# A perceiver layer on one core: the blocks of every engine put in another order, and the PSUM rooms assigned anew

## The edit

No block's arithmetic, shape or data type changes. The order in which PE, DVE, ACT and POOL issue the blocks is another one, in the first turns, in the steady turn and in the last turns. 20-odd blocks get other PSUM banks. The waits follow the new order. The four exponentials of cross attention count one common semaphore in place of four. Two groups of matmuls whose output nobody reads (`kept_warm`, four in the first turns, two in the last) are gone. Output tiles are stored in another order. The diff is cut; the parts on ACT and POOL, most of DVE and the middle of the last turns are moves of the same kind.

```diff
@@ -91,17 +91,17 @@
 FIRST, LAST = 2, 7
 ROOM = {
     "probs0": 2, "scores0": 4, "probs1": 0, "scores1": 2, "probs2": 1, "scores2": 6,
-    "probs3": 2, "scores3": 2, "values_of": 5, "sums": 4, "spread": 0, "cross_out": 1,
-    "h_t0": 1, "qkv0": 1, "q_t0": 4, "k_t0": 5, "self0": 4, "self_of0": 5,
-    "o_t0": 0, "self_probs0": 1, "self_out0": 0, "h_t1": 0, "qkv1": 0, "q_t1": 3,
-    "k_t1": 2, "self1": 2, "self_of1": 6, "o_t1": 6, "self_probs1": 0, "self_out1": 3,
-    "xf_t": 0, "logits": 0, "perm_t": 4, "sel0": 7, "sel1": 1, "xn_t": 6,
+    "probs3": 2, "scores3": 2, "values_of": 5, "sums": 4, "spread": 0, "cross_out": 3,
+    "h_t0": 1, "qkv0": 1, "q_t0": 5, "k_t0": 4, "self0": 4, "self_of0": 4,
+    "o_t0": 0, "self_probs0": 2, "self_out0": 0, "h_t1": 0, "qkv1": 0, "q_t1": 2,
+    "k_t1": 3, "self1": 2, "self_of1": 6, "o_t1": 6, "self_probs1": 1, "self_out1": 3,
+    "xf_t": 0, "logits": 0, "perm_t": 4, "sel0": 7, "sel1": 1, "xn_t": 0,
     "queries": 0, "keys0": 6, "keys1": 7, "values0": 6, "values1": 1, "max0": 0,
-    "max1": 4, "max2": 2, "max3": 2, "nm_t": 5, "fold": 0, "f1A0": 6,
-    "f1A1": 1, "f1A2": 0, "f1A3": 1, "f2A0": 6, "f2A1": 4, "f2A2": 6,
-    "f2A3": 4, "out0": 2, "out1": 6, "out2": 5, "out3": 2, "f1B0": 2,
-    "f1B1": 7, "f1B2": 7, "f1B3": 7, "f2B0": 0, "f2B1": 2, "f2B2": 4,
-    "f2B3": 6, "out4": 5, "out5": 0, "out6": 1, "out7": 3,
+    "max1": 4, "max2": 2, "max3": 2, "nm_t": 2, "fold": 2, "f1A0": 7,
+    "f1A1": 5, "f1A2": 3, "f1A3": 7, "f2A0": 2, "f2A1": 2, "f2A2": 4,
+    "f2A3": 6, "out0": 1, "out1": 6, "out2": 5, "out3": 3, "f1B0": 7,
+    "f1B1": 2, "f1B2": 5, "f1B3": 6, "f2B0": 0, "f2B1": 2, "f2B2": 4,
+    "f2B3": 6, "out4": 4, "out5": 6, "out6": 0, "out7": 4,
 }
 
...
@@ -1543,33 +1552,35 @@
                 cosines(1)
                 dve.wait_ge(S["s_sq1"], 8)
                 qk_sums(1)
-                dve.wait_ge(S["e_f2_mm"], 3)
-                slots_out_v(2)
+                dve.wait_ge(S["e_f2_mm"], 2)
+                slots_out_v(1)
                 dve.wait_ge(S["s_rotc1"], 8)
                 dve.wait_ge(S["s_rots1"], 8)
                 rotated(1)
                 dve.wait_ge(S["s_rot1"], 8)
                 dve.wait_ge(S["s_rn1"], 16)
                 q_scaled(1)
+                dve.wait_ge(S["h_rs1"], 24)
+                values_spread(1)
                 k_scaled(1)
                 dve.wait_ge(S["s_qkT_mm1"], 15)
                 q_masked(1)
+                slots_out_v(2)
+                dve.wait_ge(S["s_lg_mm"], 7)
+                with_ties()
                 slots_out_v(3)
-                with_ties()
-                dve.wait_ge(S["h_rs1"], 24)
-                values_spread(1)
-                dve.wait_ge(S["e_cp_v"], 4)
-                slots_to_rows(0, 1)
                 dve.wait_ge(S["s_perm"], 19)
                 best_logit()
-                slots_to_rows(0, 0)
+                dve.wait_ge(S["e_cp_v"], 4)
+                slots_to_rows(0, 3)
+                slots_to_rows(0, 1)
+                dve.wait_ge(S["s_pv_mm1"], 8)
+                sums_inverted(1)
                 dve.wait_ge(S["s_perm"], 20)
                 chosen(6)
-                dve.wait_ge(S["s_pv_mm1"], 8)
-                sums_inverted(1)
                 dve.wait_ge(S["s_o21"], 15)
                 averaged(1)
-                slots_to_rows(0, 3)
+                slots_to_rows(0, 0)
                 slots_to_rows(0, 2)
...
@@ -1964,9 +1968,6 @@
                 pe.wait_ge(S["w_q"], 16)
                 pe.wait_ge(S["k_xnT"], 1)
                 queries()
-                pe.wait_ge(S["k_xnT"], 1)
-                pe.wait_ge(S["w_csth"], 16)
-                kept_warm("keys0", 4)
                 pe.wait_ge(S["k_ctx_lo"], 1)
                 keys(0)
                 keys(1)
@@ -1974,113 +1975,116 @@
                 pe.wait_ge(S["k_khi"], 1)
                 max_scores(2)
                 max_scores(0)
-                pe.wait_ge(S["k_xn"], 2)
-                turn_xn()
+                pe.wait_ge(S["xv_parts"], 1)
+                pe.wait_ge(S["k_klo0"], 1)
+                values(0)
                 pe.wait_ge(S["k_khi"], 2)
                 pe.wait_ge(S["k_nmax2"], 1)
                 max_scores(3)
                 max_scores(1)
-                pe.wait_ge(S["xv_parts"], 1)
+                pe.wait_ge(S["k_xn"], 2)
+                turn_xn()
+                values(1)
                 pe.wait_ge(S["k_xnT"], 2)
-                values(0)
-                pe.wait_ge(S["k_nmax0"], 1)
-                values(1)
+                queries()
                 pe.wait_ge(S["w_csth"], 16)
                 pe.wait_ge(S["k_nmparts"], 2)
                 turn_maxima()
-                queries()
                 pe.wait_ge(S["k_nm"], 1)
+                pe.wait_ge(S["k_qlo"], 1)
+                scores(0)
+                pe.wait_ge(S["k_klo1"], 1)
                 scores(1)
-                scores(0)
-                pe.wait_ge(S["k_vx0"], 1)
                 scores(2)
-                pe.wait_ge(S["c_probs1"], 1)
-                scores(3)
-                pe.wait_ge(S["c_probs0"], 1)
+                pe.wait_ge(S["c_probs"], 1)
                 cross_values(0, False)
                 cross_values(0, True)
+                pe.wait_ge(S["c_probs"], 2)
                 cross_values(1, False)
+                scores(3)
                 cross_values(1, True)
+                pe.wait_ge(S["c_probs"], 3)
+                cross_values(2, False)
+                cross_values(2, True)
+                pe.wait_ge(S["c_probs"], 4)
+                cross_values(3, False)
+                cross_values(3, True)
+                fold()
                 pe.wait_ge(S["k_ctx_lo"], 2)
-                pe.wait_ge(S["c_probs2"], 1)
                 keys(0)
-                cross_values(2, True)
-                cross_values(2, False)
-                pe.wait_ge(S["c_probs3"], 1)
-                cross_values(3, True)
-                cross_values(3, False)
+                keys(1)
                 pe.wait_ge(S["k_khi"], 3)
                 pe.wait_ge(S["k_qrest"], 2)
                 max_scores(0)
-                keys(1)
-                pe.wait_ge(S["k_nmax0"], 2)
-                fold()
                 pe.wait_ge(S["k_khi"], 4)
                 max_scores(3)
-                pe.wait_ge(S["c_scaled"], 2)
                 max_scores(1)
-                values(1)
+                pe.wait_ge(S["k_klo0"], 2)
+                values(0)
                 pe.wait_ge(S["k_nmax3"], 2)
                 max_scores(2)
                 pe.wait_ge(S["c_dz"], 1)
                 cross_spread()
-                values(0)
+                values(1)
...
@@ PE, last_turns @@
                 self_qkv(1)
+                pe.wait_ge(S["s_x3"], 7)
+                contract(0, 1)
+                pe.wait_ge(S["e_re"], 3)
+                pe.wait_ge(S["s_pbd"], 6)
                 contract(0, 2)
-                pe.wait_ge(S["s_xf"], 7)
-                pe.wait_ge(S["s_raw1"], 8)
-                turn_xf()
                 pe.wait_ge(S["e_re"], 4)
                 contract(0, 3)
+                pe.wait_ge(S["s_qk1"], 15)
+                pe.wait_ge(S["e_cp_a"], 2)
+                turn_q(1)
+                turn_xf()
+                pe.wait_ge(S["s_qk1"], 16)
+                turn_k(1)
                 pe.wait_ge(S["s_xfT"], 7)
                 logits()
-                pe.wait_ge(S["s_qk1"], 15)
-                turn_q(1)
-                pe.wait_ge(S["s_qk1"], 16)
-                turn_k(1)
-                pe.wait_ge(S["e_cp_a"], 3)
-                select(0)
                 pe.wait_ge(S["s_qbd1"], 8)
                 pe.wait_ge(S["s_qkT1"], 8)
                 self_scores(1)
-                pe.wait_ge(S["e_cp_a"], 3)
-                pe.wait_ge(S["e_cp_v"], 3)
-                kept_warm("self_of1", 2)
+                pe.wait_ge(S["e_cp_v"], 4)
+                select(0)
                 pe.wait_ge(S["s_probs1"], 8)
-                pe.wait_ge(S["s_vbd1"], 8)
                 self_values(1)
                 select(1)
                 pe.wait_ge(S["s_o21"], 16)
...
@@ PE, turn @@
                     turn_maxima()
                 if t2 is not None:
                     pe.wait_ge(S["w_o"], 16)
+                    passed(pe, "s_x3", t2 - 1)
                     pe.wait_ge(S["c_y"], t2 + 1)
-                    pe.wait_ge(S["k_vx1"], t2 + 2)
                     cross_out()
                 if t3 is not None:
                     pe.wait_ge(S["h_second"], t3 + 1)
@@ -2318,10 +2318,11 @@
                 if t1 is not None:
                     pe.wait_ge(S["k_nm"], t1 + 1)
                     pe.wait_ge(S["k_qlo"], t1 + 1)
-                    scores(0)
-                    scores(1)
                     pe.wait_ge(S["k_vx0"], t1 + 1)
                     scores(2)
+                    scores(0)
+                    pe.wait_ge(S["c_x2"], t1)
+                    scores(1)
                 if t3 is not None:
...
```

(172 more changed lines are left out.)

807 lines of the change are left out of this document (374 added, 433 removed).

## The computation

```python
x = x + cross_attn(layernorm(x), ctx, Wq, Wk, Wv, Wo, lambdas)  # 8 heads, each the difference of two softmaxes
x = x + (self_attn_local(self_attn_global(...)) of layernorm(x)) # two causal attentions with rope, 16 heads of 16
x = x + ffn(layernorm(x), controller, f1, f2, bias)
# ffn: each of 64 slots picks, in every group of 16 tokens, the token with the largest logit,
# logits = grouped @ controller; perm = (logits == max); sel = tokens picked by perm
# inner = relu(sel @ f1 + bias); inter = inner @ f2; out = inter scattered back by perm
```

## Baseline

| | us |
|---|---|
| device time, median of 3 | 315.94 (314.82 to 316.93) |
| the profiled execution | 317.37, span 315.5 |
| PE busy | 297.1 (94%), 4494 matmuls |
| DVE busy | 217.9 (69%) |
| ACT busy | 171.8 (54%) |
| POOL busy | 90.3 (29%) |
| chain that ended last | PE 79%, DVE 16%, issue 2% |

### Profiler output for the unedited kernel

The page is one execution under the profiler, slowest core; times in us unless marked ns, Lnnn a source line. Parts: engine busy times, 40 slices in busy tenths (PEclk is TensorE's granted clock), DMA queues, the critical chain, the costliest instruction groups (busy, mean ns, idle before and its releaser), DMA issues.

```text
span 315.5 us, 10227 instructions
## 1 busy us (share of the span) xinstructions
PE 297.1 (94%) x4494; PEld 239.5 (76%) x4496; DVE 217.9 (69%) x458; ACT 171.8 (54%) x432; POOL 90.3 (29%) x152
## 2 busy tenths in 40 slices
PE   7899999999999999999999999999999999679936
PEld 7688778778777878788878787878797775357826
DVE  1865946956993899389848984986396777972262
ACT  3435476477547665866585569364945748223100
POOL 3724040332061316131612253030213204018100
PEclk9999999999999999999999999999999999969987
DMA  7999420020002000200020000000072000001002
GB/s 231 336 405 383 145 70 3 2 70 2 0 2 69 3 2 2 68 2 2 2 69 2 2 3 0 3 2 2 2 244 92 5 2 2 0 2 50 23 0 69
DMA packets 14331, 18.71 MB, mean 59 GB/s; under 512 B 1104, under 2 KB 13904, under 8 KB 14032
## 3 DMA queue, kind: packets, MB, share of 16 engines
q1 hardware_dynamic: 14288, 18.08, 17.1%
HBM read 17.02 MB, written 1.05 MB: 57 GB/s over the span
## 4 chain that ended last, share of the span: by engine, by line
PE 79%; DVE 16%; issue 2%; ACT 1%; POOL 0%; DVEq 0%; POOLq 0%
PE bank L1765 13%; PE bank L1843 9%; PE bank L1828 8%; PE bank L1773 5%; PE bank L1783 5%; PE bank L1759 5%; DVE sel_room L1238 4%; PE bank L1949 4%; PE bank L1889 4%; PE bank L1927 4%; PE bank L1878 4%; DVE nmax L1137 3%; PE bank L1804 3%; PE bank L1821 3%; PE bank L1915 3%; PE bank L1938 2%
## 5 line engine op out<-in xcount | busy, mean ns | idle before, releaser
L1137 DVE TENSOR_REDUCE nmax<-bank 128x4 f32<-128x1024 f32 x32 | 37.7, 1218 | 3.6 <-PE bank L1804 3.5
L357 POOL TENSOR_TENSOR rot_s<-raw,cst 128x160 f32<-128x160 f32 x32 | 18.9, 616 | 45.1 <-ACT raw L562 45.1
L371 POOL TENSOR_TENSOR ctx_lo<-f_w,ctx_hi 128x256 fp32r<-128x256 f32 x32 | 22.6, 739 | 26.6 <-ACT ctx_hi L538 26.6
L394 POOL TENSOR_TENSOR room<-room 128x256 f32<-128x256 f32 x8 | 5.8, 729 | 76.1 <-ACT room L520 56.5
L514 ACT ACTIVATE probs<-bank 128x1024 f32<-128x1024 f32 x24 | 24.0, 1028 | 1.1 <-PE bank L1843 1.0
L1765 PE MATMUL bank<-qkv_w,hn_t 128*128 128x384 f32 x64 | 23.7, 498 | 0.0
L1828 PE MATMUL bank<-q_hi,k_hi 64*128 64x256 f32 x128 | 20.6, 319 | 0.0
L364 POOL TENSOR_TENSOR q_lo<-room,cst 128x256 fp32r<-128x256 f32 x32 | 18.6, 613 | 4.3 <-DVE room L1122 4.3
L1200 DVE TENSOR_TENSOR q_bd<-bank,cst 128x1024 f32<-128x1024 f32 x16 | 19.2, 1219 | 0.8 <-PE bank L1759 0.6
L1783 PE MATMUL bank<-xv_hi,ctx_hi 128*128 128x256 f32 x64 | 19.3, 302 | 0.0
L1173 DVE TENSOR_TENSOR rot_c<-raw,cst 128x320 f32<-128x320 f32 x16 | 8.3, 531 | 15.8 <-ACT raw L562 15.7
(11 more groups left out here) (163 smaller groups left out, 838.7 us busy)
## 6 DMA issues: line engine op xcount, KB each, us to landing
f_w<-in_ctx_t SPq DMA_DIRECT2D x16, 256.0 KB, 3.2
f_room<-in_f SPq DMA_DIRECT2D x1, 4096.0 KB, 17.2
f_w<-in_f SPq DMA_DIRECT2D x1, 2560.0 KB, 11.3
f_w<-in_f SPq DMA_DIRECT2D x1, 1536.0 KB, 11.4
out<-x_all SPq DMA_DIRECT2D x8, 128.0 KB, 1.7
x_all<-in_x SPq DMA_DIRECT2D x1, 896.0 KB, 8.4
csth<-in_const_h SPq DMA_DIRECT2D x1, 672.0 KB, 6.3
sel_room<-in_lqkv SPq DMA_DIRECT2D x1, 384.0 KB, 6.8
```

Source lines behind the costliest of these rows:

```text
L357: last = g.tensor_tensor(rot_s[l][:, :, to], src[:, :, fr], sin, ALU.mult)
L371: last = g.tensor_tensor(ctx_lo[:, c, s], ctx_s[:, c, s], ctx_hi[:, c, s].bitcast(F32), ALU.subtract)
L1137: v.tensor_reduce(nmax[:, 4 * i:4 * i + 4], two_banks(f"max{i}").rearrange("p v (a s) -> p (v a) s", a=2), AX, ALU.max, negate=True).then_ ...
```

## Expected

The prediction took PE to bound the kernel, busy 31.86 of 32 us in a steady stretch. Its terms, -1.2 - 0.4 + 1.0 - 0.3 = -0.9 us, led from 315.9 to 315.0 us, range 311.5 to 319.0 us.

## On the chip

New time over old: 1.0039, so close to no change.

The kernel after takes 318.51 us in the median of 22 runs (315.82 to 321.17), the kernel before 317.12 us in 22 runs beside it. The ratio is 1.0039, 95% interval 1.002 to 1.0058: slower by 0.4%, against a forecast of 0.3% faster. The profiled execution has a span of 316.9 us; the one of before had 315.5 us.

What follows compares the result with a forecast made beforehand.

Steps and rivals of the forecast that it cites:

- Filling TensorE's gap at the start with values saves 1.2 us: Start: values of the first half fill PE's 1.24 us wait for the first row maximum, -1.2 us.
- Half of the four warming matmuls is saved, 0.4 us: Start: the warming matmuls go, 0.81 us of chain for three; half taken as context may lag, -0.4 us.
- The end of the first turns loses 1.0 us to the later row maxima: End of first turns: second tile's row maxima start behind both key blocks, with less PE work covering them, +1.0 us.
- The steady turns have 0.14 us each to give back, 0.3 us in all at best: Five steady turns: PE busy 31.86 of 32 us, so little to give back, -0.3 us at best.
- The last turns gain and lose nothing: End: slot rearrangements on DVE still precede the first scatter, which still starts at about half clock, 0 us.
- The way to the slower side: Steady turns: waits, 5 x 0.5 us; last turns: earlier clock fall, 1 us; 319 us. Chance of over 1% slower: 0.23.

Runs made afterwards that it cites:

- a seventh kernel: Kernel after, with spread values in VectorE's idle time and the second tile's queries behind the transpose of the maxima: 318.20 us, ratio 1.0025.

## Review

### Why the prediction was wrong

The measured result was 318.51 against 317.12 us, slower by 0.4%; the prediction had a gain of 0.9 us: 0.6 at the start, 0.3 in the steady turns, nothing at the end. Each tile has one small matmul on TensorE that transposes its row maxima, and these eight transposes serve as marks in all traces. Up to the second of them the change loses 1.6 us, in the five steady turns up to the seventh it gains 1.4 us, and from the seventh to the eighth, where the pipeline begins to drain, it loses another 1.6 us. Behind the eighth it is 0.4 us shorter.

The kernel is slower because these two losses together outweigh the gain. For the second of them the main cause was shown by an experiment: it is the place of one block on VectorE. Two operations that spread the values of the second attention layer (1.03 us) had been placed between a row maximum and the scaled and masked queries that TensorE waits for. With these two operations moved to a place where VectorE stood idle, and nothing else changed, the stretch in question fell by 1.13 us, from 30.69 to 29.56 us (29.10 us before). The kernel then took 316.92 us, a ratio of 0.9996 to the kernel before (0.9972 to 1.0019), so within the noise no loss is left. The fall of the ratio, from 1.0039, is worth 1.4 us, somewhat more than the 1.13 us of the stretch; the scatter of the times is large enough for that. What stays is 0.46 us of this stretch and the 1.6 us at the start, against which the steady turns' 1.4 us stand. No single block was shown to be the cause of the loss at the start.

- **Filling TensorE's gap at the start with values saves 1.2 us.** This step failed. The 1.24 us were the length of the row maximum on VectorE; TensorE also had a transpose to do in them and was idle for 0.81 us only, as the timeline of the kernel before has it:

```profile
16.28 0.74 PE L1804 MATMUL bank<-k_hi,q_hi 64*128 64x256 f32 x8 [0.81 <-DVE nmax L1137]
```

The values were moved into the gap and ran there, but the first transpose of the row maxima, which came at 20.1 us before and should have come 1.2 us sooner, came at 20.5 us. It follows the end of VectorE's last operation on the maxima by 0.15 us in both kernels (19.97 and 20.37 us). The four row maxima, some 1.2 us each on VectorE, set that end, and the new order put a normalisation of 0.33 us between them. Filling TensorE's idle time buys nothing where another engine's work sets the end of the stretch.
- **Half of the four warming matmuls is saved, 0.4 us.** Nothing of it was seen. The first keys started at 11.48 us, against 11.32 us with the warming matmuls: what precedes them came later. ScalarE now rounds the context ahead of the first root, and the first transpose of the normalised x started at 9.63 us against 8.73 us.
- **The end of the first turns loses 1.0 us to the later row maxima.** This held in size (1.16 us) and in part in kind: the stretch from the first to the second transpose of the maxima took 19.26 us against 18.10 us, and it closes with four row maxima in a row, 4.53 us on the chain, where three stood before. Idle times of 0.4 us behind the cast of the turned maxima and 0.48 us in the middle of the cross values, with nothing in the profile that TensorE waited for, lie in the same stretch, so the loss is not the maxima's alone. With the first turns put back on all engines the kernel took 317.77 us, ratio 1.0009 (0.9986 to 1.0033), and the second transpose was back at 38.2 us, from 39.8 us.
- **The steady turns have 0.14 us each to give back, 0.3 us in all at best.** The sign held, the size did not: the last three gave 0.41 us each, all five 1.4 us, of which 0.3 us only because the first of them followed a later start. The step that failed was to read the busy time of TensorE, 31.86 of 32 us, as the bound. In each of these turns the matmuls that select tokens had waited for a VectorE result behind the keys; the busy time of TensorE hid it. The last keys matmul and the first selection start 0.53 us apart before:

```profile
140.89 0.40 PE L1773 MATMUL bank<-ctx_lo,xk_hi 128*128 128x512 f32 x1
141.42 0.50 PE L1915 MATMUL bank<-perm_bd,xf_hi 128*128 128x512 f32 x1
```

The same keys matmul and its new follower start 0.23 us apart, that is 0.3 of the 0.41 us. With the steady turns alone changed, the kernel took 316.56 us, ratio 0.9973 (0.9944 to 1.0002).
- **The last turns gain and lose nothing.** This step failed, by 1.6 us. The prediction looked at the expert part, where there was indeed no loss: from the eighth transpose of the maxima to the last matmul it took 97.3 against 97.7 us. It had not looked at the 30 us in which the pipeline drains, and that is where the spread values were moved. With the last turns put back on all engines the kernel took 317.38 us, ratio 1.0006 (0.9979 to 1.0033), and the stretch was back at 29.12 us.
- **The way to the slower side: each steady turn gains a wait of half a microsecond, and without the two warming matmuls the clock falls earlier in the last turns.** The kernel came out on this side, but by neither of the two. The steady turns became shorter, and the granted clock from 275 to 290 us of the span is 0.77 in the mean in both traces.

The waits of the kernel before for that selection, as the view of the weight loads' waits between 124 and 186 us has them:

```profile
PEld bank L1915 <- DVE perm_bd L1259: 1.1, 2, 0.6
```

Two turns lie in this stretch, so each has a wait of 0.55 us here (a part of it runs beside the last keys matmul). In the kernel after no such line is left.

Why a block on VectorE can hold TensorE without handing it any data: the masked queries of the first layer read PSUM bank 5, and the next scores for the maxima write the pair of banks 4 and 5, so TensorE waits for that reader. In the kernel after, the masking began at 207.69 us and took 1.2 us, and the scores started at 209.04 us, right behind it. With the scaled queries alone put ahead of the spread values, TensorE's wait for the scaled queries (0.88 us) was gone, and it waited 1.06 us for the masked ones in its place; the stretch took 30.63 us. The Trainium skill, page "PSUM — Partial Sum Buffer", section "PSUM bank collisions raise a hardware error", asks for semaphores by bank and quadrant and not by address; the trace agrees in that these scores wait for the reader of their bank.

Part of what the two operations cost is not their own work. Elsewhere in the kernel after, such a pair takes 0.51 us. Here it took 1.03 us, and the scaled queries behind it 0.77 us in place of 0.42 us, while GpSimd was at work. VectorE in the kernel after:

```profile
202.86 0.51 DVE L1189 TENSOR_SCALAR v_bd<-raw,hrs 64x64 f32<-64x64 f32 x2
...
205.94 1.03 DVE L1189 TENSOR_SCALAR v_bd<-raw,hrs 64x64 f32<-64x64 f32 x2
207.00 0.77 DVE L1200 TENSOR_TENSOR turn_r<-rot_c,qk_rn 128x256 f32<-128x256 f32 x1
...
214.79 0.70 DVE L1153 CAST nm_parts<-nmax 128x32 bf16<-128x32 f32 x1
```

and GpSimd (POOL) in the same kernel:

```profile
206.18 0.73 POOL L393 TENSOR_TENSOR room<-room 128x256 f32<-128x256 f32 x1 [9.18 <-ACT room L522]
206.87 2.51 POOL L363 TENSOR_TENSOR q_lo<-room,cst 128x256 fp32r<-128x256 f32 x4
213.99 0.73 POOL L399 TENSOR_TENSOR xf_lo<-xf,xf_hi 128x256 fp32r<-128x256 f32 x1 [4.62 <-ACT xf_hi L589]
214.68 0.77 POOL L396 TENSOR_TENSOR x_all<-x_all,h 128x256 f32<-128x256 f32 x1
```

With the two operations moved away, the same scaled queries ran from 205.93 us, ahead of GpSimd's work, in 0.42 us, and the masked queries began 1.43 us sooner. The cast of the last line took 0.12 us at this place in the kernel before, where GpSimd was idle. It still took 0.70 us with the two operations moved away, and it lies on the chain to the wait of 0.36 us that remains ahead of the eighth transpose. No run moved GpSimd's work, so its part in this is read from the traces and not shown by an experiment.

### What to carry to other kernels

Ask of every moved block what stands behind it on its own engine, not only whether its own result is in time. Two operations of 1.03 us cost 1.1 us because they stood ahead of one that TensorE reads and of one that frees a bank. Ask also what the other engines do at the new place: the same two operations take 0.51 us elsewhere. Where the orders of several engines change at once, find a mark that both orders share and take the differences between marks before pricing any block. A TensorE that is 99.6% busy by its records can still hide waits of 0.3 us a turn; the waits of its weight loads show them.

### What was not expected of the hardware

- The distance between two transposes of the maxima repeated to about 0.02 us in steady turns of kernels with the same code (30.54 to 30.56 us in the last three of the five turns, in six kernels), while the medians of whole kernels come from runs that scatter by some 4 us. In a seventh kernel two of these turns took 30.65 us; why is not known. A difference of 0.4 us a turn could be read in a single trace, while with 12 runs of a kernel the 95% interval of its ratio is some 0.5% wide, or 1.5 us.
- Small operations of VectorE on SBUF took longer while GpSimd worked: a pair of 64x64 scalings 1.03 in place of 0.51 us, a 128x256 multiplication 0.77 in place of 0.42 us, a 128x32 cast 0.70 in place of 0.12 us. The masked queries, which read PSUM, ran beside GpSimd too and took their usual 1.2 us.
- In the kernel with both moves (the spread values, and the queries of the second tile behind the transpose of the maxima), TensorE stood idle for 2.45 us up to 9.95 us of the span. The granted clock was 0.50, the lower level (1.2 GHz), from 12 to 14 us, and the keys matmuls stood 0.43 us apart in place of 0.23 us. In the kernel after, an idle time of 1.75 us at the same place was followed by 1.00 throughout the first 20 us. The Trainium skill, page "TensorE: Matmul & The Clock Gate", part 1, has the half clock as the state of an idle array; the trace agrees in that the level behind the idle time is 0.50.
- In four of the five traces with the new first turns TensorE stood for 0.28 to 0.68 us at "issue" in the middle of the cross values near 29 us, three matmuls before their end. None with the old first turns has it. What it fetched or waited for was not tried.
